# Graph layers on one core: table entries for four steps read into registers at once

### What does this kernel compute?

```python
Wh = x @ W
score = W_h_i @ a1 + W_r_h_i_r @ a2 + W_h_j @ a3     # a3's part comes from dst, the others from src and type
lrelu = jnp.where(score > 0, score, ALPHA * score)
edge_e = jnp.exp(-lrelu)
e_rowsum = jax.ops.segment_sum(edge_e, src, num_segments=N)[:, None]
h_local = jax.ops.segment_sum(edge_e[:, None] * W_h_j, src, num_segments=N)
h_local = h_local / e_rowsum
```

### What was edited?

A helper `quad_of` reads the table entries of up to four consecutive steps with one call and hands out each step's share. VectorE, TensorE and SyncE call it at the first step of a turn's half, ahead of the first step's other work, and pass the values on. TensorE and SyncE also read the entries of two groups of records (16 values) at once in the first phase.

```diff
--- before.py
+++ after.py
@@ -58,6 +58,7 @@
 QB, GB, HB, HO, KT = 2, 3, 8, 4, 8
 LOAD, NEAR, MARK, TURN, CAP, SUM, ADD = 5, 3, 2, 1, -1, -2, -3
 CB = QB * GB
+QUAD = KT // 2
 TAIL = P * QB
 ROWS = (0, EDGES[0] + TAIL)
 BLOCKS = tuple(-(-n // TAIL) + NW for n in EDGES)
@@ -413,6 +414,13 @@
                 skip_runtime_bounds_check_because="the table is clamped to 0..top where it is made")
             return values
 
+        def quad_of(engine, side, which, at, ks, per, top):
+
+            if not ks:
+                return {}
+            values = entries(engine, side, which, (at + ks[0]) * per, len(ks) * per, top)
+            return {k: values[n * per:(n + 1) * per] for n, k in enumerate(ks)}
+
         def rest_of(n):
             return rest[:, n % RT, 0:TC]
 
@@ -554,9 +562,10 @@
                 for j in range(HA):
                     load_group(i, j)
 
-            def load_group(i, j):
+            def load_group(i, j, o=None):
                 since(sp, a_idx, (i * HA + j) + 1 - HA)
-                o = entries(ENG.SP, "d", 0, (i * HA + j) * GA, GA, E)
+                if o is None:
+                    o = entries(ENG.SP, "d", 0, (i * HA + j) * GA, GA, E)
                 for c in range(GA):
                     sp.dma_start(rec_a[:, j, c, :], rec_d[ds(o[c], P), :]).then_inc(a_rec[j], 16)
 
@@ -589,20 +598,26 @@
             for j in range(HA):
                 sp.wait_ge(a_sent[j], 16 * GA * ALONE)
 
-            def load_rows(i, k):
+            def load_rows(i, k, o):
                 since(sp, b_sum, (i * KT + k) + 1 - HB)
-                o = entries(ENG.SP, "s", 0, (i * KT + k) * GB, GB, E + PARTS * TAIL - TAIL)
                 for b in range(GB):
                     sp.dma_start(rows_b[:, k, b, :, :], rows_d[ds(o[b], TAIL), :].rearrange(
                         "(p q) f -> p q f", q=QB)).then_inc(b_rows[k], 16)
 
             def loads(i, end, ks=range(KT)):
+                records = end == GROUPS[0] and not (isinstance(i, int) and not 0 <= i < BOTH - 2)
                 for k in ks:
-                    if k % 2 and end == GROUPS[0] and not (isinstance(i, int) and not 0 <= i < BOTH - 2):
-                        load_group(ALONE + 2 + i, k // 2)
-                    to, slot = i + (k + LOAD) // KT, (k + LOAD) % KT
-                    if not isinstance(i, int) or to * KT + slot < end:
-                        load_rows(to, slot)
+                    if k == ks[0] or k % QUAD == 0:
+                        quad = [n for n in ks if k <= n < k - k % QUAD + QUAD]
+                        o_rows = quad_of(ENG.SP, "s", 0, i * KT + LOAD,
+                                         [n for n in quad if not isinstance(i, int) or i * KT + LOAD + n < end],
+                                         GB, E + PARTS * TAIL - TAIL)
+                        if records:
+                            o_recs = quad_of(ENG.SP, "d", 0, (ALONE + 2 + i) * HA, [n // 2 for n in quad if n % 2], GA, E)
+                    if k % 2 and records:
+                        load_group(ALONE + 2 + i, k // 2, o_recs[k // 2])
+                    if k in o_rows:
+                        load_rows(i + (k + LOAD) // KT, (k + LOAD) % KT, o_rows[k])
 
             loads(-1, GROUPS[0], range(KT - LOAD, KT))
             loads(0, GROUPS[0])
@@ -1106,10 +1121,9 @@
                 since(dve, b_onew, g - 1)
                 v.tensor_scalar(cap_b[:, p, :], wg_b[:, p, :], TOP, None, ALU.min).then_inc(b_cap, 1)
 
-            def add_sums(i, k):
+            def add_sums(i, k, w):
 
                 g = i * KT + k
-                w = entries(ENG.DVE, "s", 1, g * GB, GB, NW - 1)
                 dve.wait_ge(b_sum, g + 1)
                 since(dve, b_added, g)
                 for b in range(GB):
@@ -1126,7 +1140,13 @@
                 records = phase == 0 and not (isinstance(i, int) and not 0 <= i < BOTH - 1)
                 steps.turn(i, 4 * KT + (3 * HA if records else 0), begin // KT + 1)
                 for k in ks:
-                    for d, make in ((ADD, add_sums), (MARK, one_hot), (CAP, cap), (0, score)):
+                    if k == ks[0] or k % QUAD == 0:
+                        w = quad_of(ENG.DVE, "s", 1, i * KT + ADD,
+                                    [n for n in ks if k <= n < k - k % QUAD + QUAD
+                                     and (not isinstance(i, int) or begin <= i * KT + n + ADD < end)], GB, NW - 1)
+                    if k in w:
+                        add_sums(i + (k + ADD) // KT, (k + ADD) % KT, w[k])
+                    for d, make in ((MARK, one_hot), (CAP, cap), (0, score)):
                         to, slot = i + (k + d) // KT, (k + d) % KT
                         if (make is not one_hot or phase == 0) and (not isinstance(i, int) or begin <= to * KT + slot < end):
                             make(to, slot)
@@ -1526,10 +1546,11 @@
                     last = t_.transpose(bank[0][:, :].bitcast(BF16)[:, c * P:(c + 1) * P], one_a[:, j % 2, c, :], identb[:, :])
                 last.then_inc(a_turned, 1)
 
-            def pick_rows(i, j):
+            def pick_rows(i, j, w=None):
 
                 p, n = j % 2, i * HA + j
-                w = entries(ENG.PE, "d", 1, n * GA, GA, NW - 1)
+                if w is None:
+                    w = entries(ENG.PE, "d", 1, n * GA, GA, NW - 1)
                 pe.wait_ge(a_oneT, n + 1)
                 for b in range(BANKS_A):
                     since(pe, a_copied[b], n)
@@ -1585,10 +1606,9 @@
                     last = t_.transpose(bank[4][:, :].bitcast(BF16)[:, c * P:(c + 1) * P], one_b[:, k % HO, c, :], identb[:, :])
                 last.then_inc(b_turned, 1)
 
-            def src_scores(i, k):
+            def src_scores(i, k, w):
 
                 g = i * KT + k
-                w = entries(ENG.PE, "s", 1, g * GB, GB, NW - 1)
                 pe.wait_ge(b_oneT, g + 1)
                 since(pe, b_lr, g)
                 for c in range(CB):
@@ -1621,14 +1641,19 @@
 
                 for k in ks:
                     j = AHEAD + k // 2
+                    if k == ks[0] or k % QUAD == 0:
+                        quad = [n for n in ks if k <= n < k - k % QUAD + QUAD]
+                        w_s = quad_of(ENG.PE, "s", 1, i * KT, [n for n in quad if valid(0, n)], GB, NW - 1)
+                        w_d = quad_of(ENG.PE, "d", 1, (ALONE + i) * HA + AHEAD,
+                                      [n // 2 for n in quad if n % 2 == 0 and records(n // 2)], GA, NW - 1)
                     if valid(TURN, k):
                         turn_one_hot(i + (k + TURN) // KT, (k + TURN) % KT, phase)
                     if valid(0, k):
-                        src_scores(i, k)
+                        src_scores(i, k, w_s[k])
                     if valid(SUM, k):
                         weighted_sums(i + (k + SUM) // KT, (k + SUM) % KT)
                     if k % 2 == 0 and records(k // 2):
-                        pick_rows(ALONE + i + j // HA, j % HA)
+                        pick_rows(ALONE + i + j // HA, j % HA, w_d[k // 2])
                     if k % 2 and records(k // 2) and not (isinstance(i, int) and i == BOTH - 1):
                         turn_marks(ALONE + i + (j + 1) // HA, (j + 1) % HA)
```

### What does the profiler show before the change?

One profiled execution on the slowest core, in us unless ns is written; L12 is line 12 of the kernel. 1 busy time (PEld: TensorE's weight loads), 2 busy tenths in 40 slices (PEclk: granted clock), 3 DMA queues, 4 the chain that ended last, 5 costly groups with the idle time before them and its releaser, 6 DMA issues.

```text
span 2875.2 us, 60106 instructions
## 1 busy us (share of the span) xinstructions
PE 1737.3 (60%) x13156; PEld 1445.8 (50%) x13157; DVE 1600.4 (56%) x6216; ACT 909.1 (32%) x2495; POOL 1953.8 (68%) x2209
## 2 busy tenths in 40 slices
PE   2764533444468787776888839555565555555554
PEld 1542433333356666665666624355455555555554
DVE  6755211111167677676666677565656665656564
ACT  1621322222256666666777757200000000000000
POOL 0676777777777666665888830377777777777774
PEclk8866655665589999999999979777777777777786
DMA  3022222222244434342333325422222222222225
GB/s 82 24 51 62 50 54 53 53 53 52 52 129 116 109 100 112 99 115 75 91 91 96 97 58 231 158 54 55 54 55 55 54 55 54 55 54 55 54 54 79
DMA packets 388249, 219.26 MB, mean 76 GB/s; under 512 B 275426, under 2 KB 354182, under 8 KB 388006
## 3 DMA queue, kind: packets, MB, share of 16 engines
q1 hardware_dynamic: 335650, 112.14, 17.0%
q0 software_dynamic: 52480, 105.88, 13.2%
HBM read 133.75 MB, written 87.42 MB: 77 GB/s over the span
## 4 chain that ended last, share of the span: by engine, by line
PE 29%; issue 24%; DVE 21%; POOL 15%; DVEq 5%; SPq 2%; DMA 1%; ACT 0%; POOLq 0%; ACTq 0%
PE bank L1431 28%; POOL rows_d L721 14%; DVE onehots L1094 6%; DVE xs L1215 4%; DVEq L411 3%; DVE area L1117 3%; DVE onehots L1207 2%; DVE sc_b L1098 1%; DVE work L991 1%; DVEq L1117 1%; PE bank L1585 1%; SPq L503 1%; DVE cap_b L1107 1%; DVE work L1035 1%; DVEq L1215 0%
## 5 line engine op out<-in xcount | busy, mean ns | idle before, releaser
L721 POOL DMA_INDIRECT rows_d<-area,idx_a x832 | 861.8, 1036 | 338.6 <-issue 309.6
L764 POOL DMA_INDIRECT area<-msg_d,rec_c x808 | 765.0, 947 | 378.4 <-issue 242.8
L1431 PE MATMUL bank<-area,onehots 128*128 128x128 f32 x3232 | 577.6, 356 | 457.0 <-DVE onehots L1207 226.3
L1431 PEld LDWEIGHTS bank<-area,onehots 128*128 128x128 f32 x3232 | 547.5, 266 | 487.8 <-issue 482.9
L1431 PE MATMUL bank<-table,work 128*128 x5430 | 543.3, 235 | 109.9 <-DVE lr_b L1100 59.8
L1431 PEld LDWEIGHTS bank<-table,work 128*128 128x128 bf16 x5430 | 421.0, 100 | 237.4 <-issue 150.8
L1215 DVE TENSOR_TENSOR xs<-xs,bank 128x256 f32 x808 | 338.3, 419 | 230.6 <-PE bank L1431 115.7
L1351 ACT ACTIVATE onehots<-work,cap_b 128x128 f32<-128x128 bf16 x978 | 303.4, 390 | 163.9 <-DVE cap_b L1107 161.9
L1207 DVE TENSOR_SCALAR onehots<-table,rel_c 128x256 f32<-128x256 f32 x808 | 250.4, 371 | 143.5 <-PE bank L1431 126.0
L1431 PE MATMUL bank<-xs,onehots 128*128 128x130 f32 x1956 | 278.9, 296 | 73.7 <-DVE area L1117 71.3
L734 POOL TENSOR_SCALAR work<-iota_cb,rel_b 128x128 bf16<-128x128 bf16 x450 | 262.6, 605 | 76.6 <-issue 38.0
(11 more groups left out here) (214 smaller groups left out, 1412.2 us busy)
## 6 DMA issues: line engine op xcount, KB each, us to landing
xs<-rows_d SPq DMA_DIRECT2D x489, 132.0 KB
msg_d<-area SPq DMA_DIRECT2D x49, 512.0 KB, 2.6
rec_a<-rec_d SPq DMA_DIRECT2D x832, 2.5 KB
rows_d<-area,idx_a POOLq DMA_INDIRECT x832
rec_c<-rec_d SPq DMA_DIRECT2D x808, 2.5 KB
area<-msg_d,rec_c POOLq DMA_INDIRECT x808
out_x<-xs SPq DMA_DIRECT2D x1, 3072.0 KB
xs<-in_x SPq DMA_DIRECT2D x6, 448.0 KB, 6.6
```

Source lines behind the costliest of these rows:

```text
L721: nc.gpsimd.indirect_dma_start(out=rows_d[0:E + TAIL, :], out_offset=bass.IndirectOffsetOnAxis(ap=idx_a[:, j, c:c + 1], axis=0), in_=rows_ ...
L764: nc.gpsimd.indirect_dma_start(out=msg_c[:, g, j, :], out_offset=None, in_=msg_d[:, :], in_offset=bass.IndirectOffsetOnAxis(ap=rec_c[:, g, ...
L1431: return t_.matmul(o, l, r, start=start, stop=stop)
```

### How long did it take before?

| | |
|---|---|
| time, median of 3 | 2876.18 us |
| the profiled execution: its time, its span | 2877.06 us, 2875.2 us |
| granted TensorE clock, mean of the span | 0.786 of full |
| busy, whole span | PE 60%, DVE 56%, ACT 32%, POOL 68% |
| first phase of sums, about 830 to 1340 us, 88 steps | 510 us; busy: PE 401, DVE 371, ACT 341, POOL 345 |
| second phase, about 1340 to 1690 us, 75 steps | 350 us; busy: PE 273, DVE 227, ACT 256, POOL 263 |
| granted clock in the two phases | 0.97 and 0.96 |

### What happened to the run time?

Change in run time: +0.58%.

The changed kernel took 2892.23 us in the median of five runs (2885.93 to 2901.03), against 2876.12 us before (2875.72 to 2876.23): a ratio of 1.0058, 95% interval 1.0047 to 1.0069. The profiled execution of it took 2901.03 us, the longest of the five, with a span of 2898.8 us. So its trace shows somewhat more loss than the median does.

What follows compares the result with a forecast made beforehand. It took the tied table reads of VectorE and TensorE to lie on the path in both phases of sums; savings of 37 us in the second and 26 us in the first, 63 us together, gave 2813 us, range 2782 to 2870.

Steps and rivals of the forecast that it cites:

- the price of a read of twelve: VectorE's table read in both phases of sums: about 0.82 us for twelve entries, against 4 x 0.746 = 2.98 us.
- the good half: VectorE's table reads: four entries take only 344 ns where three take 746 ns, so longer reads were taken as cheap.
- the other half: VectorE's table reads: if each entry costs a third of 746 ns, a read of twelve is a lump of 2.98 us.
- VectorE's read lies on the path: Both phases of sums: the next scores wait for VectorE's read and additions; shortening it saves 0.54 us a step.
- tied with VectorE's: Second phase: TensorE's read and 1.43 us of score matmuls end together with VectorE's read and 1.16 us of additions.
- the 88 us: Both phases of sums: VectorE's shorter reads save 0.54 us a step over 163 steps, before deductions.
- GpSimd's one-hots were the limit: Second phase, 75 steps: 3.50 us of one-hots a step allow hardly over 0.6 us gain; 0.5 taken, or 37 us.
- the limit set by GpSimd's transfers: First phase, 88 steps: four indirect transfers a step make 5.8 us; a gain of 0.3 us taken, or 26 us.
- The way to slower: Both phases of sums: a 2.98 us lump stops VectorE and another TensorE at different moments; 0.1 us a step, 2892 us; slower 0.11.
- the right doubt: VectorE's reads: no row shows a read of twelve, runs start at odd places, each entry may cost a third of 746 ns.

### Why was the prediction wrong?

The prediction was 2813 us with a range of 2782 to 2870, and a chance of 0.11 for slower. The kernel took 2892 us. The main cause of that outcome: VectorE's runs of twelve entries begin off a multiple of four, so that one read takes 2.74 us in place of 0.85 us. This eats the whole gain of 81 us that the change brings when the runs of VectorE and SyncE begin at a multiple of four. And its single long stop lowers TensorE's clock, which makes the kernel 16 us slower than before.

**The step that failed is the price of a read of twelve.** It was put at 0.82 us on VectorE, by a slope from reads of four and eight entries (SyncE: 301 and 536 ns). Those reads all begin at a multiple of their own length, thus of four; VectorE's new runs all begin three past one. They took 2.74 us, or 2735 / 12 = 228 ns an entry. With each run begun at a multiple of four, VectorE took 0.85 us for the same twelve and the kernel 2795.6 us. With the same second copy of the table, but the old starts, it was 2.74 us and 2892 us again. So the slope was right for runs that begin at a multiple of four, and the kernel's own runs on VectorE and SyncE are not of that kind. Runs of twelve that begin one or two past a multiple of four were in no run, so the rule is shown for two kinds of start alone. The reads of three had carried the warning: 746 ns for three where four cost 344 ns. The prediction named that row, drew the good half from it and left the other half to its last paragraph.

The Trainium skill's page "Runtime: NRT & Kernel Launch", section "Instruction fetch mechanics", puts a load into registers at about 200 ns for each register, even in bulk. The page means loads from HBM, while the tables here lie in SBUF. VectorE's runs that begin three past a multiple of four come near that figure, with 228 ns an entry. Those that begin at a multiple don't: 850 / 12 = 71 ns an entry. Here the measurement decides.

**Why slower, and not just the same.** Four reads of 0.746 us became one of 2.74 us, so VectorE reads a little less than before in all. What turns this into a loss is what the one long read, the lump, does to TensorE's clock. Before, TensorE stood idle about 0.7 us at a stretch in each step and kept a granted clock of 0.96 in the second phase. Now, in a step with the long read, it stands idle 2.39 us, and the clock goes down to its lower level, 1.2 GHz in place of 2.4: the granted clock of the 3.6 us behind the pause was 0.53, the weighted sums there take 2.94 us in place of 1.57, and the granted clock of the phase is 0.85. With 24 filler matmuls in the pause, whose results nothing uses, and TensorE idle 1.10 us there, the clock stood at 0.98, the second phase took 342.0 us in place of 365.1, and the kernel 2875.5 us, the time of before. So 23 of the 27 us that the second phase lost are the clock's in these profiled executions. That of the changed kernel was a long one (2901 us); in an execution of 2891 us with the same starts and a second copy of the table, the phase took 363.1 us, which makes it 21 of 25. The other 4 us fit GpSimd's pause: it is idle 2.99 us at the lump, and at 3.5 us of one-hots a step it can't catch up much in the 3.7 us steps that follow. That part is argued and wasn't tested by itself. Nor was filler put into the first phase, so what the clock of 0.87 costs there, with a phase 8 us shorter than before, stays open.

The Trainium skill's page "TensorE: Matmul & The Clock Gate", section "Part 1: The HAM clock gate", says that the engine's default state is the throttled one and that activity releases it; the run with filler matmuls agrees, as it added nothing else and took the clock of the second phase from 0.85 to 0.98.

**What the prediction had right.** VectorE's read lies on the path: with VectorE's part alone put back, the other two engines' reads still joined, the kernel took 2875.8 us, no different from before. TensorE's was said to lie on it as well, tied with VectorE's. Its saving of 4 x 0.776 - 0.856 = 2.25 us in four steps brought nothing there, which fits such a tie; whether it brings something once VectorE's read is short wasn't tested.

**Sizes.** With the starts moved, the change brought 81 us, close to the 88 us that the prediction had worked out before it took anything off. That closeness is in part luck, as the two phases missed in opposite ways. In the second, GpSimd's one-hots were the limit, as said: it gained 337.9 - 310.3 = 27.6 us, 0.37 us a step where 0.5 was taken, and it was for them that TensorE's matmuls waited longest in all (us in total, times, longest, from 1330 to 1570 us):

```profile
PE bank L1609 <- POOL work L752: 25.8, 44, 1.1
```

In the first phase the limit set by GpSimd's transfers, 5.8 us a step, was too high, since it was drawn from averages over the whole kernel and counted idle time as cost: GpSimd was busy 364 us of that phase, 4.1 us a step. The phase ran at 473.0 / 88 = 5.4 us a step and gained 55 us where 26 was taken. That is 0.63 us a step, more than the (2.98 - 0.85) / 4 = 0.53 us that VectorE's reads save; which part of the change brought the rest isn't shown.

**The way to slower** gave 2892 us, the time that was measured, from the right doubt (runs that begin at odd places, a third of 746 ns an entry) but with half the mechanism. In the second phase, where the loss is, TensorE had no lump of its own: its runs begin at multiples of four and took 0.86 us. (In the first, its reads of twelve and sixteen in a row left it idle once in eight steps, for some 1.4 us.) The loss went through its clock, which that way didn't have, so that it names the measured time is luck. And the doubt got a chance of 0.11, though every run of VectorE's could be seen in the diff to begin at 24i - 9 or 24i + 3, and no row of a fast read began at such a place.

### What carries over to other kernels?

When table entries are read into registers in larger runs, work out the first index of each run for each engine, with its lead or lag. Here a run of twelve took VectorE 0.85 us from a multiple of four and 2.74 us from three past one, and a copy of the table moved by one entry turned a loss of 16 us into a gain of 81 us. An extrapolated duration holds only for accesses of the same kind as the rows it comes from. And gathering many short waits into one long one isn't neutral even at an equal sum: ask how long TensorE stands idle in it, and look at the granted clock and at the matmuls right behind the pause.

### What did the runs show of the hardware?

- Reads of table entries into registers, on VectorE: 344 ns for four, 746 ns for three, 850 ns for twelve from a multiple of four, 2735 ns for twelve from three past one. SyncE: 301, 672, 757 and 2497 ns. TensorE: 776 ns for three, 594 ns for eight, 856 ns for twelve from a multiple of four.
- The shorter read at the end of the first phase, nine entries on VectorE, shows the same: 864 ns from a multiple of four, 2064 ns from three past one.
- Three entries cost more than four or, on TensorE, than eight. One in four of the reads of three begins at a multiple of four, and the shortest of VectorE's 163 still took 740 ns, so a start at a multiple of four doesn't help a read of three.
- Behind a pause of 2.39 us TensorE was at the lower clock for the next twelve matmuls and six transposes (granted clock 0.53; 2.94 and 0.83 us in place of 1.57 and 0.51 us); pauses of 0.65 and 1.10 us in the same place, in the other runs, did not (1.58 us each).
